# Attention with rings of three PSUM banks, narrow products side by side, batches written out, and maxima turned on VectorE

**Profile.** The page is one execution under the profiler, slowest core; times in us unless marked ns, Lnnn a source line. Parts: engine busy times, 40 slices in busy tenths (PEclk is TensorE's granted clock), DMA queues, the critical chain, the costliest instruction groups (busy, mean ns, idle before and its releaser), DMA issues. The chain is left out here.

```text
span 2073.7 us, 31961 instructions
## 1 busy us (share of the span) xinstructions
PE 1986.0 (96%) x10594; PEld 1251.4 (60%) x10594; DVE 1559.7 (75%) x2595; ACT 1059.5 (51%) x1398; POOL 976.0 (47%) x405
## 2 busy tenths in 40 slices
PE   7999999999999999999999999687899999999997
PEld 6888874444444444444444444465688888888886
DVE  6455657787767787777877875587779888888876
ACT  3232225555545555455555556355656556557554
POOL 1000007566656666566666667587234334334332
PEclk9999999999999999999999999899899999999999
DMA  6749367033303333123333000797101101101110
GB/s 248 262 163 317 139 200 157 7 83 83 78 24 66 83 83 80 37 56 78 83 82 78 12 12 12 237 339 270 67 1 62 61 0 61 61 3 57 62 41 22
DMA packets 117718, 200.20 MB, mean 97 GB/s; under 512 B 7632, under 2 KB 41424, under 8 KB 117584
## 3 DMA queue, kind: packets, MB, share of 16 engines
q1 hardware_dynamic: 117584, 198.48, 33.2%
HBM read 122.43 MB, written 75.50 MB: 95 GB/s over the span
## 5 line engine op out<-in xcount | busy, mean ns | idle before, releaser
L200 DVE TENSOR_REDUCE att_mx<-att_sm 128x1 f32<-128x512 f32 x1024 | 670.9, 675 | 206.4 <-PE att_sm L189 206.1
L660 POOL TENSOR_TENSOR att_psum<-att_probs 128x2048 f32<-128x2048 f32 x127 | 582.2, 4584 | 404.4 <-PE att_den L811 351.5
L696 ACT ACTIVATE att_probs<-att_st 128x1024 f32<-128x1024 f32 x512 | 497.4, 1022 | 428.0 <-PE att_st L770 367.2
L189 PE MATMUL att_sm<-att_ks,att_qs 96*128 96x512 f32 x1024 | 453.0, 449 | 5.7 <-DVE att_mx L200 5.4
L1375 POOL TENSOR_TENSOR ffn_a<-ffn_a,ffn_v 128x512 f32<-128x512 f32 x128 | 219.9, 1718 | 385.0 <-DVE ffn_v L1396 385.0
L189 PEld LDWEIGHTS att_sm<-att_ks,att_qs 96*128 96x128 f32 x1024 | 190.0, 188 | 343.1 <-DVE att_mx L200 221.1
L770 PE MATMUL att_st<-att_qs,att_ks 98*128 98x512 f32 x1024 | 324.5, 400 | 6.8 <-issue 4.5
L786 PE MATMUL att_o<-att_probs,att_vg 128*32 128x512 f32 x2048 | 276.6, 612 | 0.1
L770 PEld LDWEIGHTS att_st<-att_qs,att_ks 98*128 98x128 f32 x1024 | 194.8, 191 | 45.0 <-issue 11.0
L1318 ACT ACTIVATE ffn_g<-ffn_v,ffn_lower_bias 128x512 f32<-128x512 f32 x128 | 93.1, 728 | 233.9 <-DVE ffn_v L1396 233.9
L1529 PE MATMUL ffn_h<-ffn_x_hi,wf_hi 128*128 128x512 f32 x512 | 205.2, 401 | 4.3 <-DVE ffn_x_lo L1450 4.3
(11 more groups left out here) (135 smaller groups left out, 2699.2 us busy)
## 6 DMA issues: line engine op xcount, KB each, us to landing
att_qs<-q_hi SPq DMA_DIRECT2D x64, 256.0 KB, 9.9
att_ks<-k_hi SPq DMA_DIRECT2D x32, 512.0 KB, 9.8
prj_ct<-in_ctxT SPq DMA_DIRECT2D x8, 1024.0 KB, 9.6
prj_xt<-in_x SPq DMA_DIRECT2D x8, 1024.0 KB, 11.8
k_hi<-prj_kh SPq DMA_DIRECT2D x8, 1024.0 KB, 5.0
k_lo<-prj_kl SPq DMA_DIRECT2D x8, 1024.0 KB, 7.1
v<-prj_vt SPq DMA_DIRECT2D x8, 1024.0 KB, 4.4
att_qs<-q_lo SPq DMA_DIRECT2D x32, 256.0 KB, 8.3
```

The lines of the kernel that those rows point to most:

```text
L189: nc.tensor.matmul(self.sm_ps[n % 2][:], self.qs[g][0:STACK, half, j, st * P:(st + 1) * P], self.ks[g][0:STACK, j, th * NT:(th + 1) * NT], ...
L200: nc.vector.tensor_reduce(self.mx2[h % 2][:, i // SB, i % SB:i % SB + 1], self.sm_ps[n % 2][:], AX_X, ALU.max).then_inc(self.sm_read, 1)
L660: nc.gpsimd.tensor_tensor(psum[q % 2][:], probs[:, slot], probs[:, slot + 1], ALU.add).then_inc(sum_done, 1)
L696: nc.scalar.activation(probs[:, s % PS, 2 * p:2 * p + 2], st_ps[p][:], ACT.Exp, scale=SCALE).then_inc(exp_done, 1)
```

**Old kernel.**

| | before |
|---|---|
| time, median of 3 | 2073.91 us (2072.23 to 2075.72) |
| the profiled execution | 2075.48 us, span 2073.7 us, granted clock 0.984 |
| TensorE busy | 1986.0 us, 96% |
| VectorE busy | 1559.7 us, 75% |
| ScalarE busy | 1059.5 us, 51% |
| GpSimd busy | 976.0 us, 47% |
| maxima of `att_sm` (L200, VectorE) | x1024, 670.9 us, 675 ns each |
| exponentials (L696, ScalarE) | x512, 497.4 us, 1022 ns each |
| addition of two steps (L660, GpSimd) | x127, 582.2 us, 4584 ns each |
| TensorE busy from 1000 to 1200 us | 200.00 us |

**Reference program.**

```python
# x, ctx: (4, 1024, 512); 16 heads of 32
def attention(q, k, v):
    qh, kh, vh = proj(q, w_q, b_q), proj(k, w_k, b_k), proj(v, w_v, b_v)
    scores = einsum('bhsd,bhtd->bhst', qh, kh) / sqrt(32)
    attn = softmax(scores)
    return einsum('bhst,bhtd->bhsd', attn, vh) @ w_o.T + b_o
x = x + tanh(g_xattn[0]) * attention(layernorm(x), ctx, ctx)
x = x + tanh(g_ffn[0]) * ffn(layernorm(x))   # 512 -> 2048 -> 512
```

**Change tried.** The scores for the softmax and for the maxima each get a ring of three single banks in place of the two double banks and the two banks. In a step the wide products alternate, then both narrow groups follow. One exponential covers one head (512 columns) instead of two. The maxima are split by short reductions on VectorE and turned there with its 32x32 transpose, so four DMAs bring the rows. The denominators are turned, inverted for one column in 32 and turned back in place of one copy and eight reciprocals. The loop over batches is written out on every engine; the projections use three banks instead of four.

```diff
+RING = 3
+SCORES = GH * KT
+def back(i):
+    return RING if i >= RING else i + 1 + (SCORES - 1 - i) % RING
...
-        self.mneg = m.sb("mneg", [P, GH * QT])
-        self.m_hi = m.sb("m_hi", [GH * QT, P], F32R)
-        self.m_lo = m.sb("m_lo", [GH * QT, P], F32R)
-        self.sm_ps = [m.ps(f"sm{i}") for i in range(2)]
+        self.m_sum = m.sb("m_sum", [P, GH * QT, 2], F32R)
+        self.m_parts = m.sb("m_parts", [P, 2, GH * QT], F32R)
+        self.m_rows = m.sb("m_rows", [P, 2 * GH * QT])
+        self.sm_ps = [m.ps(f"sm{i}") for i in range(RING)]
...
     def put_rows(self, sp, b, h):
         g, half = place(h)
-        sp.wait_ge(self.m_lo_done, HALVES * b + h + 1)
-        for r, src in ((0, self.m_hi), (1, self.m_lo)):
-            sp.dma_start(words(self.qs[g][STACK + r:STACK + r + 1, half]), words(src[:])).then_inc(self.rows_in, DMA)
+        sp.wait_ge(self.m_turned, HALVES * b + h + 1)
+        for w in range(P // DH):
+            sp.dma_start(words(self.qs[g][STACK:MROWS, half]).rearrange("r j (s u) -> r (j s) u", u=P)[:, :, w * DH:(w + 1) * DH],
+                         self.m_rows[w * DH:(w + 1) * DH]).then_inc(self.rows_in, DMA)
...
         if i == 0 and half == 0:
             pe.wait_ge(self.qk_in[g], QK_LOADS * DMA * (b + 1 + h // HALVES))
-        if i == 1 and not (isinstance(b, int) and HALVES * b + h == 0):
-            pe.wait_ge(self.m_lo_done, HALVES * b + h)
-        if not (isinstance(b, int) and BTILES * b + n < 2):
-            pe.wait_ge(self.sm_read, BTILES * b + n - 1)
-        nc.tensor.matmul(self.sm_ps[n % 2][:], self.qs[g][0:STACK, half, j, st * P:(st + 1) * P],
+        if not (isinstance(b, int) and BTILES * b + n < RING):
+            pe.wait_ge(self.sm_read, BTILES * b + n - back(i) + 1)
+        nc.tensor.matmul(self.sm_ps[i % RING][:], self.qs[g][0:STACK, half, j, st * P:(st + 1) * P],
                          self.ks[g][0:STACK, j, th * NT:(th + 1) * NT], start=True, stop=True).then_inc(self.sm_done, 1)
-    def turn_maxima(self, pe, b, h):
-        pe.wait_ge(self.mneg_done, HALVES * b + h + 1)
-        self.nc.tensor.transpose(self.sm_ps[1][0:GH * QT, 0:P], self.mneg[:], self.ident[:]).then_inc(self.mT_done, 1)
...
     def maxima(self, dve, b, n):
         nc = self.nc
         h, i = divmod(n, MTILES)
         dve.wait_ge(self.sm_done, BTILES * b + n + 1)
-        nc.vector.tensor_reduce(self.mx2[h % 2][:, i // SB, i % SB:i % SB + 1], self.sm_ps[n % 2][:],
+        nc.vector.tensor_reduce(self.mx2[h % 2][:, i // SB, i % SB:i % SB + 1], self.sm_ps[i % RING][:],
                                 AX_X, ALU.max).then_inc(self.sm_read, 1)
         if i == MTILES - 1:
             dve.wait_ge(self.sm_read, BTILES * b + n + 1)
-            nc.vector.tensor_reduce(self.mneg[:], self.mx2[h % 2][:], AX_X, ALU.max, negate=True).then_inc(self.mneg_done, 1)
-    def split_maxima(self, dve, b, h):
+            nc.vector.tensor_reduce(self.m_sum[:, :, 1], self.mx2[h % 2][:], AX_X, ALU.max).then_inc(self.m_sum_done, 1)
+            nc.vector.tensor_reduce(words(self.m_sum[:, :, 0]), self.mx2[h % 2][:], AX_X, ALU.max, negate=True).then_inc(self.m_sum_done, 1)
+            nc.vector.tensor_reduce(self.m_parts[:, 0], self.mx2[h % 2][:], AX_X, ALU.max, negate=True).then_inc(self.m_hi_done, 1)
+    def turn_maxima(self, dve, b, h):
         nc = self.nc
         n = HALVES * b + h + 1
-        dve.wait_ge(self.mT_done, n)
-        nc.vector.tensor_copy(self.m_hi[:], self.sm_ps[1][0:GH * QT, 0:P]).then_inc(self.m_hi_done, 1)
+        dve.wait_ge(self.m_sum_done, 2 * n)
+        with nc.allow_low_precision(reason="the second part of a split: a sum of two numbers, rounded as any second part is"):
+            nc.vector.tensor_reduce(self.m_parts[:, 1], words(self.m_sum[:]), AX_X, ALU.add).then_inc(self.m_lo_done, 1)
         dve.wait_ge(self.m_hi_done, n)
-        nc.vector.tensor_tensor(self.m_lo[:], self.sm_ps[1][0:GH * QT, 0:P], self.m_hi[:].bitcast(F32),
-                                ALU.subtract).then_inc(self.m_lo_done, 1)
+        dve.wait_ge(self.m_lo_done, n)
+        if not (isinstance(b, int) and HALVES * b + h == 0):
+            dve.wait_ge(self.rows_in, P // DH * DMA * (n - 1))
+        nc.vector.transpose(self.m_rows[:], words(self.m_parts[:]).rearrange("p r c -> p (r c)")).then_inc(self.m_turned, 1)
...
-PBANKS = 4
+PBANKS = 3
 MAX_AFTER = {PNCH - 3: (2, 2, 2, 2, 1, 1, 1, 1, 0, 1, 0, 1),
              PNCH - 2: (2, 2, 2, 2, 1, 1, 1, 1, 0, 1, 0, 1),
-             PNCH - 1: (1, 1, 1, 1, 0, 1, 1, 1, 1, 1, 1, 2)}
-TURN_AFTER = 4
...
+        inv = m.sb("inv", [P, NT // DH, 1])
         o_fin = [m.sb(f"o_fin{i}", [P, NT]) for i in range(2)]
-        st_ps = [ctx.enter_context(nc.psum_tensor(f"att_st{i}", [P, 2, NT], F32)) for i in range(2)]
+        st_ps = [m.ps(f"st{i}") for i in range(RING)]
...
             def exps(b, s):
-                for p in range(2):
-                    act.wait_ge(st_done, 2 * BSTEPS * b + 2 * s + p + 1)
-                    if p == 0:
+                for j in range(GH):
+                    act.wait_ge(st_done, GH * (BSTEPS * b + s) + j + 1)
+                    if j == 0:
                         act.wait_ge(pv_done, BSTEPS * b + s + 1)
                         act.wait_ge(sum_done, PAIRS * b + s // 2 + 1)
-                    nc.scalar.activation(probs[:, s % PS, 2 * p:2 * p + 2], st_ps[p][:], ACT.Exp,
+                    nc.scalar.activation(probs[:, s % PS, j], st_ps[(GH * s + j) % SCORES % RING][:], ACT.Exp,
...
-            def read_denominator(b, h):
-                act.wait_ge(ones_done, PAIRS * b + KT // 2 * (h + 1) + 2)
-                nc.scalar.copy(den[h % 2][:], den_ps[:]).then_inc(den_read, 1)
...
-            E8 = NT // KT
-            def invert(b, h, e):
-                if e == 0:
-                    dve.wait_ge(den_read, HALVES * b + h + 2)
-                ins = nc.vector.reciprocal(den[h % 2][:, e * E8:(e + 1) * E8], den[h % 2][:, e * E8:(e + 1) * E8])
-                if e == KT - 1:
-                    ins.then_inc(inv_done, 1)
+            def spread(b, h):
+                dve.wait_ge(ones_done, PAIRS * b + KT // 2 * (h + 1) + 2)
+                dve.wait_ge(o_done, HALVES * b + h + 1)
+                nc.vector.transpose(den[h % 2][:], den_ps[:]).then_inc(den_read, 1)
+            def invert(b, h):
+                dve.wait_ge(den_read, HALVES * b + h + 2)
+                dve.wait_ge(inv_done, HALVES * b + h)
+                nc.vector.reciprocal(inv[:], den[h % 2][:].rearrange("p (c w) -> p c w", w=DH)[:, :, 0:1]).then_inc(inv_short, 1)
+            def gather(b, h):
+                dve.wait_ge(inv_short, HALVES * b + h + 1)
+                nc.vector.transpose(den[h % 2][:].rearrange("p (c w) -> p c w", w=DH),
+                                    inv[:].broadcast_to([P, NT // DH, DH])).then_inc(inv_done, 1)
+            DIVIDE = {(0, 0): spread, (0, 2): invert, (1, 2): gather}
...
+                    if s >= BEFORE and ((s - BEFORE) % KT, k) in DIVIDE:
+                        DIVIDE[(s - BEFORE) % KT, k](b, (s - BEFORE) // KT)
                     n = MTILES + AHEAD + PER * s + k
                     if exists(b, n, BTILES):
                         lead.maxima(dve, b, n)
+                        if n % MTILES == MTILES - 1:
+                            lead.turn_maxima(dve, b, n // MTILES)
...
-                if kt == 0 and p == 0:
-                    pe.wait_ge(rows_in, 2 * DMA * (HALVES * b + h + 1))
-                pe.wait_ge(exp_done, 2 * BSTEPS * b + 2 * s + p + 1)
-                for j in (2 * p, 2 * p + 1):
-                    mm = nc.tensor.matmul(st_ps[p][:, j % 2], ks[g][0:MROWS, j, kt * P:(kt + 1) * P],
-                                          qs[g][0:MROWS, half, j], start=True, stop=True)
-                mm.then_inc(st_done, 1)
+                if i == 0:
+                    pe.wait_ge(rows_in, P // DH * DMA * (HALVES * b + h + 1))
+                if not (first and GH * s + j < RING):
+                    pe.wait_ge(exp_done, GH * (BSTEPS * b + s) + j - back(i) + 1)
+                nc.tensor.matmul(st_ps[i % RING][:], ks[g][0:MROWS, j, kt * P:(kt + 1) * P],
+                                 qs[g][0:MROWS, half, j], start=True, stop=True).then_inc(st_done, 1)
...
                 tiles = [n for n in range(MTILES + AHEAD + PER * s, MTILES + AHEAD + PER * (s + 1))
                          if exists(b, n, BTILES)]
-                turn = s % KT == KT - 2 and exists(b, s // KT + 1, HALVES)
-                if exists(b, s, BSTEPS):
-                    scores(b, s, 0)
-                    for n in tiles[0:1]:
+                for j in range(GH):
+                    for n in tiles[j:j + 1]:
                         lead.scores_for_max(pe, b, n)
-                    scores(b, s, 1)
-                    if turn:
-                        lead.turn_maxima(pe, b, s // KT + 1)
-                    else:
-                        for n in tiles[1:2]:
```

(83 more changed lines are left out.)

**Outcome.** Change in run time: -4.3%.

The kernel after takes 1983.27 us (1983.14 to 1986.69, 4 runs) against 2074.39 us (2072.23 to 2075.72, 4 runs) before: a ratio of 0.9566, 95% interval 0.9549 to 0.9582, so 91 us faster.

The account below looks back on a forecast made before the run. The prediction took TensorE to bound attention, with steps shortened by grouping wide and narrow products. From 2074 us it took 53 for the order and 5 for loop ends and turn, added 8 for the rings: about 2024 us, range 1990 to 2055.

Parts of the forecast that it names:

- TensorE sets the pace: Attention stage: TensorE is busy without a gap from 1000 to 1200 us, and VectorE's idle time is mostly waiting for it.
- The eight wide products together: TensorE's attention step: all eight wide products in a row, 0.34 + 1.50 + 0.25 us of a 3.66 us step.
- the seam of the two narrow groups: TensorE's attention step, value products beside ones products: some 0.07 us may overlap, making the step 3.59 instead of 3.66 us.
- the loop ends and TensorE's turn of the maxima together: Attention: loop ends and the turn of the maxima on TensorE go away, saving some 5 us.
- What the rings give back: Attention: loss where VectorE first turns the denominators, 0.5 us 32 times, 16 us; half hidden, so 8 us.
- VectorE would have slack otherwise: VectorE in attention: eight reciprocals of 0.54 us per half go, leaving slack except where it first turns the denominators.
- The reasoning on the third bank: Fourth product for the maxima waits for the first maximum, 1.2 us, against TensorE's 1.4 us; it just fits.
- The fear that bursts against the rings would make TensorE wait 0.4 us in every step: Attention, rings of three: bursts of four maxima and exponentials cost 100 us, about 2116 us; chance of slower 0.10.

**Why the prediction was right in direction and too small in size.**

The forecast was 2024 us, a gain of 50 us; the measured time is 1983.3 us, a gain of 91 us.

**The main cause of the outcome** is TensorE's new order within a step of attention, with the two groups of narrow products (four with the values, four with ones) side by side, carried by a third bank for the maxima. It shortens a step from 3.83 to 3.51 us; 29 halves of eight steps each gain 2.55 us, some 74 us of the 91. With the fourth score product of a step put back between the two narrow groups, nothing else changed and TensorE busy without a gap from 1000 to 1150 us, steps took 3.83 us again and the kernel 2057.5 us, 74 us more. Most of the rest is the loops: with them put back, the kernel took 2002.0 us, 18.7 us more.

**That TensorE sets the pace, and that putting its wide and narrow products together shortens the step, was right.** The forecast read from the start times that a wide product costs 0.42 us between the narrow groups but 0.25 us among its own kind. It measured 0.43 us between them in the run with the score product put back, and 0.235 us among wide ones. The eight wide products together were forecast at 2.09 us and took 2.08.

**The term that failed first was the seam of the two narrow groups.** The forecast took 1.00 us for the value products and 0.57 us for the ones products from before, and let at most 0.07 us of them overlap, as the value products were 1.07 us long and the next product started after 1.00. Behind each other they take 0.88 and 0.55 us, 0.14 us less. So the step became 3.51 us and not 3.66 to 3.59, and the gain per step 0.32 us and not the 0.21 us that went into the sum: some 28 us over 256 steps. The distance of a product to a follower of another shape could not be carried over to a follower of the same shape. The trace of before already held the right size: its last steps have no products for the maxima, and there the narrow groups stand side by side and take 0.88 and 0.55 us from start to start:

```profile
1289.74 1.06 PE L786 MATMUL att_o<-att_probs,att_vg 128*32 128x512 f32 x8
1290.62 0.61 PE L811 MATMUL att_den<-att_psum,att_ones 128*32 128x256 f32 x8
1291.17 1.19 PE L770 MATMUL att_st<-att_qs,att_ks 98*128 98x512 f32 x4
```

The Trainium skill, "TensorEngine Tiling (Array Packing)", section "Key Properties", says that changing the tiling mode, not just the tile, drains TensorE. The starts agree: the value products with a wide follower need 1.00 us, with a narrow one 0.88 us. No run shows apart whether a drain is what the 0.12 us are.

**The second term that failed was the loops.** The forecast put 5 us on the loop ends and TensorE's turn of the maxima together. The turn alone comes to about that: the two steps around it took 3.72 and 4.11 us instead of 3.83 each, 0.17 us a half. So the loops stood at next to nothing. Four loop jumps in the steady part of before cost 16.7 us by the lengths of the steps, and putting the loops back cost 18.7 us. In before each costs twice: the engine that jumps idles 2.19 to 2.53 us and TensorE with it 1.92 to 2.33 us, and behind the gap TensorE runs at the lower clock for a while, where the value products take up to 1.94 us instead of 1.07. With the loops put back, TensorE's own jumps left gaps of 3.55 and 5.54 us and cost most, while at VectorE's jumps TensorE idled 1.22 and 1.35 us and kept its clock. The forecast had looked at a stretch without a jump only, where TensorE had no gap. The profile's slices of some 52 us showed 9 tenths of the clock or more in all of attention, too coarse for dips of a few microseconds.

**What the rings give back came out near the forecast by luck.** The forecast had 8 us, all of it in the step in which VectorE first turns the denominators: 0.5 us, half of them hidden. That step took 3.58 us, 0.08 us above 3.50. The other 0.19 us of a half are in a step that the forecast put at nothing, since VectorE would have slack otherwise: the second turn of the denominators and the turn of the maxima come ahead of its maxima there, and the step took 3.69 us. Together that is some 9 us over 32 halves. The ring for the softmax scores gives back more, which the forecast had not: in the last steps, without products for the maxima, the fourth score product waits for an exponential, and a step takes 3.05 us after against 2.55 before, some 4.5 us over nine steps.

```profile
1198.87 0.96 PE L778 MATMUL att_st<-att_qs,att_ks 98*128 98x512 f32 x3
1200.06 0.50 PE L778 MATMUL att_st<-att_qs,att_ks 98*128 98x512 f32 x1 [0.23 <-ACT att_probs L706]
```

The reasoning on the third bank held: in an ordinary step the fourth product for the maxima comes 1.51 us behind the first, whose maximum is done by then (it starts 0.54 us behind its product and takes 0.68 us; the rows that the forecast named for its 0.54 us do not show it, the trace does).

**The fear that bursts against the rings would make TensorE wait 0.4 us in every step was wrong for three banks and right for two.** With two banks for the maxima the kernel took 2098.0 us at 3.98 us a step, 0.47 us more than with three and slower than before. With the order alone changed in the kernel before, it took 2180.9 us at 4.30 us a step: the narrow groups shortened to 0.89 and 0.54 us, but the eight wide products took 2.87 us, against 2.08 us in the kernel after, with two waits for VectorE.

**That VectorE's fewer reciprocals shorten no step as such, for which the forecast had no term, was right but for a remainder.** With ScalarE's copy and the eight reciprocals back the kernel took 1994.9 us, 11.7 us more, and seven of eight steps were at 3.50 us. One step per half took 4.00 us, where the reciprocal waits for the copy, so a half took 28.5 us against 28.25, some 7.5 us of the 11.7.

Attention starts 1.9 us later in the kernel after, which was not forecast; why stays open. Not tried apart were the three banks of the projections, the maxima turned on VectorE, and the single banks with one exponential per head.

**What to carry to other kernels.**

Where TensorE has no gap, read what each product costs by the distance of the starts, with the shape of its neighbours beside it, and look for a place in the trace where the order that you want stands already; here products of one shape belonged side by side. Count how many buffers the resulting burst needs before moving anything: the new order took 1983 us with three banks for the maxima and 2098 us with two. A loop with a long body, as this one of 64 steps, can cost several microseconds per jump (1.5 to 7.7 us here), a lowered clock included, and it shows in the lengths of single steps rather than in shares of slices.

**What the runs showed of the hardware.**

- Four narrow products of 32 columns on 512 columns of data took 1.00 us with a wide follower and 0.88 us with a narrow one; a single wide product between narrow groups took 0.42 to 0.43 us to the next start against 0.235 us among wide ones.
- A jump to the head of the loop over batches left TensorE idle for 2.33 and 2.19 us and VectorE for 2.53 and 2.44 us before, and TensorE for 3.55 and 5.54 us in the run with the loops put back. Behind each of these TensorE's granted clock was at the lower level for a while: 0.92 on the mean from 564 to 574 us, 0.83 from 824 to 834 us.
- A gap of 2.29 us near 334 us before, a wait for the rows of the maxima with no jump, had the same fall behind it: the value products took 1.94 us.
- A gap of 1.50 us at the same place in the kernel after had no such fall behind it: the granted clock is 1.00 from 300 to 350 us. Nor had gaps of 1.22 and 1.35 us in the run with the loops put back.
- VectorE's 32x32 transpose of 128x512 f32 took 0.716 us from PSUM and 0.702 us with a broadcast source; a reciprocal of 128x16 took 0.235 us against 0.539 us for 128x64.
